# Block products for the queries and values of four head chunks, and a new spread of the attention units

### What is the reference?

```python
xn = layernorm(x)                                  # x: (4, 4096, 1024)
q, k, v = split(xn @ Wqkv.T + bqkv)                # 16 heads of 64
# attention over the 4 sequences at each position
out = softmax(scale * einsum('bnd,bmd->bnm', q, k)) @ v
s = out @ Wproj.T + bproj
logits = (xn @ sel_w.T + sel_b).reshape(b, s, 1024, 8)
comp = einsum('bsi,noi->bsno', xn, comp_w) + comp_b
f = comp[argmax(logits)]                           # one of 8 per output channel
x = x + s * silu(f)
```

### Which lines change?

For chunks 3 to 6 queries and values are made together by the seven block products, in a new order `paired_chunk`, in which the three key units and the four score units of the chunk before are set between the products. VectorE adds the results (`add_c11`, `add_c22`, `add_c12`) and builds the weight sums for them too. Chunk 2 starts its scores three units later and does 8 of them. Three attention units stand inside chunk 6, seven behind chunk 7's first products, and the other 22 one in each of gate rounds 0 to 21. The copies of the base row for the selector wait for the paired chunks, whose kept sums use the same buffers. In the epilogue five buffers hold residuals in place of three, and the last unit is computed, gated and stored in halves.

```diff
-NQKV = 90
+NQKV = 58
+NPAIR = 4
...
-FIRST_FFN_UNIT = 12
+    return [FIRST_FFN_UNIT + rnd] if FIRST_FFN_UNIT + rnd < 32 else []
+FIRST_FFN_UNIT = 10
... sync_program
         load_base(e, 0)
+        store_weights(e, 0)
+        for j in range(8):
+            spread(e, j)
+        e.wait_ge(c12_ok, NPAIR)
+        e.wait_ge(c22_ok, NPAIR)
         copy_base(e, 0)
         copy_base(e, 1)
-        store_weights(e, 0)
-        for j in range(FIRST_FFN_UNIT + 2):
+        for j in range(8, FIRST_FFN_UNIT + 2):
             spread(e, j)
... tensor_program
+        def paired_chunk(c):
+            g = c - 3
+            if g:
+                e.wait_ge(c11_ok, g)
+            else:
+                e.wait_ge(qkv_out, 35)
+                e.wait_ge(tx_ok, 4)
+            product_2(g)
+            product_1(g)
+            weight_wait(e, c * 3 + 1)
+            qkv_matmuls(c, 1, 1)
+            product_6(g)
+            score_matmuls(4 * c - 4)
+            if g:
+                e.wait_ge(c12_ok, g)
+            product_5(g)
+            qkv_matmuls(c, 1, 2)
+            score_matmuls(4 * c - 3)
+            product_7(g)
+            product_3(g)                  # waits for s5_ok
+            score_matmuls(4 * c - 2)
+            qkv_matmuls(c, 1, 3)
+            score_matmuls(4 * c - 1)
+            product_4(g)
...
-                    if c == 2 and 1 <= at <= 8:
-                        score_matmuls(at - 1)
-                    elif c > 2 and at == 0:
-                        score_matmuls(4 * c - 1)
-                    if at >= 9:
-                        score_matmuls(4 * c + at - 9)
-        score_matmuls(31)
+                    if c == 2 and at >= 4:
+                        score_matmuls(at - 4)
+                    elif c == 7 and at < 8 and at % 2:
+                        score_matmuls(24 + at // 2)
+        for j in range(28, 32):
+            score_matmuls(j)
... scalar_program
+            if paired(c):
+                key_bias(c)
+                snap_s1(g)
+                if c == 5:
+                    exponential(0)
+                qkv_evict(c, 1, 1)
+                snap_u2(g)
+                snap_s5(g)                # waits for c11_ok
+                qkv_evict(c, 1, 2)
+                snap_u3(g)
+                qkv_evict(c, 1, 3)
+                evict_c21(g)
+                continue
... vector_program
         for j in range(8):
             products(j)
         token_sums()
-        for j in range(8, 16):
+        combine(0)
+        for j in range(8, 12):
             products(j)
-        softmax_head(0)
-        softmax_tail(0)
-        for j in range(16, 20):
-            products(j)
-        for c in range(5, NC):
-            for j in range(4 * (c - 5), 4 * (c - 5) + 4):
-                weigh_values(j, 0)
-            if c == 7:
-                combine(0)
+        for c in range(3, 7):
+            g = c - 3
+            add_c11(g)
+            if c < 6:
+                combine(g + 1)
+            if c == 5:
+                softmax_tail(0)
+            if c == 6:
+                for j in range(3):
+                    weigh_values(j, 0)
+            add_c22(g)
+            add_c12(g)
+            if c == 4:
+                softmax_head(0)
             for j in range(4 * c, 4 * c + 4):
                 products(j)
+        for j in range(3, FIRST_FFN_UNIT):
+            weigh_values(j, 0)
+        combine(NPAIR)
+        for j in range(28, 32):
+            products(j)
         softmax_head(1)
... epilogue
+            for q in range(2 if u == 15 else 1):
+                part = slice(q * 512, q * 512 + 512) if u == 15 else slice(0, 1024)
+                e.wait_ge(proj_pe, u + 1 + q)
```

More of the change, by code:

```diff
@@ L40, in qkv_unit, with paired, qk_home, pair_pieces @@
         return tb * 6 + c * 3 + comp
-    return 24 + (c - 2) * 11 + (tb, 3 + tb, 7 + tb)[comp]
+    if 3 <= c < 7:
+        return 35 + (c - 3) * 3 + tb - 1
+    return (24 if c == 2 else 47) + (tb, 3 + tb, 7 + tb)[comp]
+def paired(c):
+    return 3 <= c < 7
+def qk_home(c):
+    return c if c < 3 else (c - 3) % 2
+def pair_pieces(g):
+    return (3 * g + 9, 3 * g + 11) if g < NPAIR else (24 + 2 * (g - NPAIR), 25 + 2 * (g - NPAIR))
 def sel_step(oc, n, h):
@@ L147, in build_program, with kept @@
     Aw = (Aw0[:], f6[:, 0:512])
[L148 removed]
+    def kept(g, i):
+        if g >= NPAIR:
+            return snap[:, i, :]
+        return stage[:, i, :] if i < 2 else qk[:, 2, 0, :].bitcast(F32)
     slot = [es0.enter_context(nc.psum_tensor(f"slot{i}", [128, 1024], F32)) for i in range(4)]
@@ L152, in build_program, with qkv_bank @@
     aux = sD
-    def qkv_bank(u):
-        return slot[(u % 6) // 2][:, (u % 2) * 512:(u % 2) * 512 + 512]
     def aux_bank(i):
         return aux[:, (i % 2) * 512:(i % 2) * 512 + 512]
+    def qkv_bank(u):
+        if 35 <= u < 47:
+            return aux_bank(1 if u < 41 else 0)
+        v = u if u < 35 else u - 47
+        return slot[(v % 6) // 2][:, (v % 2) * 512:(v % 2) * 512 + 512]
     def sem(name):
@@ L218, in build_program @@
     silu_ok = sem("silu_ok")
-    xr_in = [sem(f"xr_in{i}") for i in range(3)]
+    xr_in = [sem(f"xr_in{i}") for i in range(5)]
     proj_pe = sem("proj_pe")
@@ L242, in weight_wait, with piece_used @@
             e.wait_ge(w_in[home(i)], 16 * 4)
+    def piece_used(e, i):
+        if paired(i // 3) and i % 3 != 1:
+            e.wait_ge(p4_pe, i // 3 - 2)
+        else:
+            e.wait_ge(qkv_pe, qkv_unit(i // 3, i % 3, 3) + 1)
     def difference(d):
@@ L278, in store_weights, with residual @@
         e.wait_ge(scr_in, 64 * (s + 1))
+    def residual(u):
+        return abuf[:, u % 5, :].bitcast(F32) if u % 5 < 2 else stage[:, u % 5 - 2, :]
     def load_residual(e, u):
-        if u < 3:
+        if u < 2:
+            e.wait_ge(p2_ok, 32)
+        elif u < 5:
             e.wait_ge(diff_ok, 56)
         else:
-            e.wait_ge(out_ok, u - 2)
-        e.dma_start(out=stage[:, u % 3, :],
-                    in_=xf_h[u // 2, :, (u % 2) * 1024:(u % 2) * 1024 + 1024]).then_inc(xr_in[u % 3], 16)
+            e.wait_ge(out_ok, u - 4)
+        e.dma_start(out=residual(u),
+                    in_=xf_h[u // 2, :, (u % 2) * 1024:(u % 2) * 1024 + 1024]).then_inc(xr_in[u % 5], 16)
     def store_unit(e, u):
-        e.wait_ge(out_ok, u + 1)
-        e.dma_start(out=out_h[u // 2, :, (u % 2) * 1024:(u % 2) * 1024 + 1024],
-                    in_=outs[:, u % 4, :]).then_inc(o_done[u % 4], 16)
+        for q in range(2 if u == 15 else 1):
+            part = slice(q * 512, q * 512 + 512) if u == 15 else slice(0, 1024)
+            tok = (u % 2) * 1024
+            e.wait_ge(out_ok, u + 1 + q)
+            e.dma_start(out=out_h[u // 2, :, tok + part.start:tok + part.stop],
+                        in_=outs[:, u % 4, part]).then_inc(o_done[u % 4], 16)
     def sync_program(e):
@@ L328, in sync_program @@
             load_residual(e, u)
[L329 to L332, removed]
+            if u >= 4:
+                store_unit(e, u - 4)
+        for u in range(12, 16):
+            store_unit(e, u)
         for i in range(4):
-            e.wait_ge(o_done[i], 64)
+            e.wait_ge(o_done[i], 80 if i == 3 else 64)
     def tensor_program(e):
@@ L349, in qkv_matmuls @@
             u, i = qkv_unit(c, comp, tb), c * 3 + comp
-            if u >= 6:
+            if u == 41:
+                e.wait_ge(dif_ok, 1)
+            if 35 < u < 47:
+                e.wait_ge(qkv_out, u)
+            elif u in (47, 48):
+                e.wait_ge(c21_ok, NPAIR)
+            elif u in (49, 50):
+                e.wait_ge(c11_ok, NPAIR)
+            elif u in (51, 52):
+                e.wait_ge(c12_ok, NPAIR)
+            elif u >= 6 and u != 35:
                 e.wait_ge(qkv_out, u - 5)
@@ L402, in tensor_program, with product_1, product_2 @@
         X22 = xnT[:, KH:KC, 1024:2048]
+        def product_1(g):
+            a = pair_pieces(g)[0]
+            weight_wait(e, a)
+            if g:
+                e.wait_ge(c21_ok, g)
+            product(sA, weight(a)[:, 0:KH, :], X11, True, p1_pe)
+        def product_2(g):
+            a = pair_pieces(g)[0]
+            weight_wait(e, a)
+            product(sB, weight(a)[:, KH:KC, :], X21, True, p2_pe)
         def first_products(r):
             oc, p = r // 4, r % 4
-            a, b = 24 + 2 * r, 25 + 2 * r
-            weight_wait(e, a)
             if r == 0:
                 e.wait_ge(qkv_out, NQKV)
-            else:
-                e.wait_ge(c21_ok, r)
-            product(sA, weight(a)[:, 0:KH, :], X11, True, p1_pe)
+            product_1(NPAIR + r)
             if r:
@@ L420, in first_products, with product_6, product_5, free_c @@
                     select_read(oc, 2 * p - 2, 1)
[L421 to L428, removed]
+            product_2(NPAIR + r)
+        def product_6(g):
+            e.wait_ge(comb_ok, 4 * g + 4)
+            e.wait_ge(s1_ok, g + 1)
+            product(sA, comb[:, g % 2, 1], Tx[:, 1], False, p6_pe)
```

(165 more changed lines are left out.)

85 lines of the change are left out of this document (26 added, 59 removed).

### Where does the old version spend its time?

How to read it: one execution, slowest core, us unless ns; L and a number is a source line. 1 busy time by engine, 2 the same in 40 slices (tenths; PEclk the granted TensorE clock), 3 DMA queues, 4 the chain that set the end, 5 groups by cost and what they waited for, 6 DMA issues and landing times.

```text
span 1057.1 us, 14503 instructions; the slowest of 8 cores (1047.2 to 1057.1 us)
## 1 busy us (share of the span) xinstructions
PE 1014.4 (96%) x4816; PEld 456.4 (43%) x4816; DVE 764.5 (72%) x802; ACT 351.2 (33%) x389; POOL 103.4 (10%) x163
## 2 busy tenths in 40 slices
PE   3897997999999999999999999999999999999997
PEld 1442443444444444444444444444444444444443
DVE  5657257868778878777977788785776677577676
ACT  4642342443324322432343243224323422421200
POOL 2010000110111111111101101111111011000100
PEclk9998998999999999999999999999999999999999
DMA  9623255885547555744555484544444345532398
GB/s 248 173 38 83 33 103 115 172 188 120 120 100 168 126 114 113 174 104 100 132 128 120 100 176 124 119 101 101 100 100 100 81 120 101 118 65 56 63 300 274
DMA packets 44503, 131.30 MB, mean 124 GB/s; under 512 B 6416, under 2 KB 6544, under 8 KB 44432
## 3 DMA queue, kind: packets, MB, share of 16 engines
q0 software_dynamic: 21888, 54.54, 31.7%
q1 hardware_dynamic: 22544, 75.85, 22.9%
HBM read 117.52 MB, written 8.65 MB: 119 GB/s over the span
## 4 chain that ended last, share of the span: by engine, by line
PE 92%; DMA 4%; DVE 2%; issue 1%; ACT 0%; POOL 0%; SPq 0%; DVEq 0%; ACTq 0%; POOLq 0%
PE slot L396 37%; PE slot L378 37%; PE slot L357 13%; PE slot L505 5%; DMA ring<-w 2%; PE slot L367 1%; DMA abuf<-scr 1%; DMA xt<-x 1%; DVE prod L742 0%; PE slot L345 0%; POOL ring L970 0%; DVE P2q L778 0%; DVE Tx L724 0%; DVE Tx L721 0%; DVE Tx L722 0%
## 5 line engine op out<-in xcount | busy, mean ns | idle before, releaser
L378 PE MATMUL slot<-xnT,ring 128*128 128x512 bf16 x1792 | 405.0, 379 | 0.0
L378 PEld LDWEIGHTS slot<-xnT,ring 128*128 128x128 bf16 x1792 | 175.3, 98 | 211.4
L863 DVE SCALAR_TENSOR_TENSOR mask<-slot,bd,Mx 128x1024 uint16<-128x1024 f32 x96 | 123.0, 1282 | 113.5 <-PE slot L378 113.4
L396 PE MATMUL slot<-Tx,comb 128*128 128x512 bf16 x768 | 174.9, 379 | 0.0
L357 PE MATMUL slot<-xnT,ring 128*128 128x512 bf16 x576 | 137.1, 390 | 10.4 <-DVE xnT L711 8.1
L878 DVE COPY_PREDICATED Fg<-mask,Cb 128x1024 bf16<-128x1024 uint16 x112 | 134.0, 1221 | 4.5 <-DVE Cb L832 4.5
L396 PE MATMUL slot<-xnT,ring 128*128 128x512 bf16 x512 | 115.7, 379 | 0.4 <-ACT vA L563 0.4
L396 PEld LDWEIGHTS slot<-Tx,comb 128*128 128x128 bf16 x768 | 75.2, 98 | 90.6
L867 DVE SCALAR_TENSOR_TENSOR Mx<-slot,bd,Mx 128x1024 f32<-128x1024 f32 x80 | 102.7, 1283 | 8.7 <-DVE mask L863 0.5
L970 POOL DMA_DIRECT2D ring<-w x96 | 52.1, 551 | 564.9 <-PE slot L396 388.1
L357 PEld LDWEIGHTS slot<-xnT,ring 128*128 128x128 bf16 x576 | 54.6, 100 | 80.2 <-issue 24.3
(11 more groups left out here) (74 smaller groups left out, 739.8 us busy)
## 6 DMA issues: line engine op xcount, KB each, us to landing
stage<-stage SPq DMA_DIRECT2D x56, 512.0 KB, 4.0
stage<-ws POOLq DMA_DIRECT2D x56, 512.0 KB, 7.0
ring<-w POOLq DMA_DIRECT2D x96, 256.0 KB, 5.3
abuf<-scr SPq DMA_DIRECT2D x64, 256.0 KB, 4.8
xt<-x SPq DMA_DIRECT2D x16, 512.0 KB, 9.3
stage<-xf SPq DMA_DIRECT2D x16, 512.0 KB, 7.0
out<-Tx SPq DMA_DIRECT2D x16, 512.0 KB, 5.8
stage<-ws SPq DMA_DIRECT2D x8, 512.0 KB, 4.1
```

Of the source, the lines that this page charges most:

```text
L378: mm = e.matmul(ps[:, q * 512:(q + 1) * 512], difference(d)[:, k, :], xnT[:, k, tok:tok + 512], start=(k == 0), stop=(k == KC - 1))
L396: mm = e.matmul(ps[:, q * 512:(q + 1) * 512], stat[:, k, :], mov[:, k, q * 512:(q + 1) * 512], start=(first and k == 0), stop=(k == KH - 1 ...
L863: e.scalar_tensor_tensor(out=mask[:, h, :], in0=ps[:], scalar=bd[:, col:col + 1], in1=Mx[:, h, :], op0=ALU.add, op1=ALU.is_gt).then_inc(ma ...
```

### How long did it take before?

| | us |
|---|---|
| device time, median of 2 runs | 1055.54 (1055.31 to 1055.78) |
| the profiled execution: its own time | 1058.64 |
| its span on the slowest core | 1057.1 |
| TensorE busy in the span | 1014.4 (96%) |
| VectorE busy in the span | 764.5 (72%) |
| TensorE busy in 0 to 80 | 55.51 of 80 |
| TensorE busy in 80 to 118, granted clock 0.91 | 32.34 of 38 |
| TensorE busy in 118 to 222 | 97.56 of 104 |
| TensorE busy in 222 to 998 (the gate rounds) | 775.66 of 776 |
| TensorE busy in 998 to 1057 | 53.30 of 59 |
| mean of one copy `snap<-slot`, 128x1024 f32, on ScalarE (L591, L597) | 1.01 |
| start of the last VectorE add of the epilogue, and its length | 1052.87, 1.22 |

### Faster or slower?

The changed kernel took 1081.25 us (median of 11 runs), beside 1057.4 us of the kernel before (10 runs): about 24 us slower. The changed kernel was slower with less work on the engine that bounds it.

A forecast was written before the change was run, and what follows sets the result against it. TensorE was taken to bound the kernel, busy 1014.4 of 1057.1 us, with VectorE taking back more than was saved. Sum: 1055.5 + 14 + 1.7 - 1.5 = 1069.7, lowered to 1068 us, range 1052 to 1078 us.

The forecast's parts named there:

- the seam: Chunk 7 to the gate rounds: TensorE, through near 218 us, stands about 15 us for VectorE; gate rounds begin 14 us later.
- The saving: Paired chunks: seven products for eight units each, so 4 x 1.8 = 7 us of TensorE work go.
- Idle inside the new chunks: Each paired chunk: 4.1 us of VectorE chain behind one 1.8 us product, 2.3 us idle, 9 us in four.
- The wait behind the token sums: Chunk 2: its 5.66 us wait and the slow matmuls after it, 3.49 us for 8, move to chunk 3's start, not away.
- VectorE's own floor: From `add_c11` of chunk 6, near 186 us: units, adds, `products` and a `combine`, 48 us; last scores end near 236 us.
- The base of the sum: The 1055.5 us from which the forecast's sum started.
- Slow matmuls: Start of the gate rounds: some 1.7 us more for slow matmuls after the idle stretch.
- The tail: End of the kernel: halving the last unit takes about 1.5 us off.
- The shading: The sum of 1069.7 us lowered to 1068 us, as some waits may overlap better.
- The rival named: VectorE keeps up at the seam: 7 us, 1.5 us and an idle stretch of about 5 us go; 1042 us; no separate chance.

### Why was the prediction wrong?

The forecast was 1068 us, in 1052 to 1078, and most likely within 2%; the kernel took 1081.25 us, slower by 2.4%. The direction was right, and so were the places of the loss; the seam, the stretch from chunk 7 to the first gate round, was mis-sized.

**The main cause** of the measured outcome is this seam, where two queues were late at once. VectorE had seven attention units (3.33 us each) ahead of the last `products`, and SyncE held the copies of the selector's base row behind a transfer that waits for the third of those units. Behind the copies come GpSimd's addition and ScalarE's cast of a selector row, and behind the cast, in ScalarE's queue, the evictions of keys and values that TensorE waits for. TensorE stood 19 us there. Moving only the copies earlier left the time at 1081.67 us, because an 18.15 us wait for VectorE replaced the 19 us wait for ScalarE. Moving only four attention units into the gate rounds gave 1076.5 us; both together gave 1068.7 us. The second cause is the place of `add_c11`, an addition whose result TensorE needs, behind a product that waits for TensorE: 2.01 us of idle in each of the four new chunks, and 8.4 us of device time when it was put ahead. With all of it mended, and all seven units moved, the kernel took 1052.93 us, 0.55% under the kernel before (ratio 0.9945, 0.9928 to 0.9961).

**The saving** was put at 7 us of TensorE's work. Right: 32 matmuls went, and without the waits a new chunk takes 1.73 us less than an old one.

**Idle inside the new chunks** was put at 2.3 us each, 9 us in four. It measured 2.01 us each, 8.0 us, by the very chain foretold. Right in mechanism and nearly in size.

**The wait behind the token sums** was said to move to chunk 3's start and not away. Right: 6.5 us there, 5.66 us before.

**The seam** was the step that failed. The prediction counted VectorE's queue alone, 48 us from 186 us, and put the start of the gate rounds 14 us later; it was 22.1 us later (22.9 by the medians of the cores). Two things were wrong in it.
- The copies of the base row. They were not followed through SyncE's queue at all. By their own semaphores they could go near 201 us; they went at 217.29 us, behind the transfer that waits for attention unit 5. Then much was in flight at once: the DMA share in 216 to 236 us was 0.97, the first copy landed after 8.2 us where the median in the kernel before was 4.0, and three attention units waited 5.3 us for their weights (0.34, 1.84 and 3.12 us; 1.9 to 4.2 us in all on the other cores).
- VectorE's own floor was put too low. The count, 186 + 48, has the last `products` end at 234 us. They ended at 243.72 us, and with the copies out of the way still at 240.35 us. Waits inside the queue are in that, which the count had at nothing: in the run with the copies earlier 3.46 us for the weights of a unit and 2.29 us for a score.

**The base of the sum** was 1055.5 us, the median of the two runs known then; over ten runs it was 1057.4 us. So 1.9 us of the miss is no step of the argument.

**Slow matmuls** were put at 1.7 us behind the start of the gate rounds. There they cost 1.2 us: the projection began 23.3 us later and the gate rounds 22.1. But they cost 5.4 us in all, as they also stand ahead of the gate rounds, at the seam and in two of the new chunks. In chunks 3 and 4 the granted clock was 1.00 up to a wait of only 2.01 us, and behind it 0.52 and 0.71 (the 8 matmuls at 123.46 us took 3.52 us, those at 146.28 us 2.47 us); in chunks 5 and 6 it stayed at 1.00 behind the same wait (1.89 us). Behind the 18.98 us of idle the last unit of chunk 7 ran at a granted clock of 0.50, 1.2 GHz, and took 3.57 us. The Trainium skill, "TensorE: Matmul & The Clock Gate", section "What's actually happening", has the clock pass at one of two levels, 2.4 GHz busy and 1.2 GHz after idle time. By that the trace agrees for this unit: 0.50 of 2.4 GHz, and 3.57 us for the 1.89 us of a unit at 1.00.

**The tail** was put at 1.5 us less. From the projection's start to the end of the span it took 60.3 us, 61.2 us before: 0.9 us.

**The shading.** The sum stood at 1069.7 us and was shaded down to 1068 because some waits might overlap better. The overlap went the other way: a second queue was late under the first. The rival named, that VectorE keeps up and the time is 1042 us, did not come.

### What carries over to other kernels?

When a change moves work between stages, follow each queue that holds a wait across the seam, the DMA-issuing one too, and ask for every transfer what stands ahead of it: here two copies whose own semaphores were met near 201 us were issued at 217.29 us, behind a neighbour's wait. A wait that the profile puts down to one engine may have a second floor just under it. Look at when every other input of the waiting stretch was ready: here VectorE reached the products 0.5 us after the keys that the named wait was for. And in a queue that feeds another engine, put the instruction that someone waits for ahead of the one that itself must wait. Before a difference of a few us between two profiles is read, look at all cores: the slowest core of one run need not be that of the next (here core 1 of the changed kernel, core 5 with the copies moved).

### What did the runs show of the hardware?

A queue that meets an unmet wait held everything behind it: ScalarE stood 27.42 us for one row of the selector while six finished units of keys and values waited for eviction behind it, and SyncE kept two ready copies 16 us behind one transfer. The Trainium skill, "TensorE: Matmul & The Clock Gate", in the row "Engine queue depth" of its first table, calls the queues of ScalarE, VectorE and GpSimd strict first-in-first-out; the traces here agree, as in none of them did an eviction pass the cast ahead of it.

A wait of 2.01 us could cost TensorE its clock and did not always: the granted clock behind it was 0.52, 0.71, 1.00 and 1.00 in four chunks with the same order of work. What decides between them no run shows.
